# One row of score shifts for each image, heads stacked on the partitions, and the three-tile sums cut in two

## The diff under test

The shift is computed once for each image instead of once for each pair, from 64 keys (32 of either neighbour) which are loaded into a tile of their own; both pairs use the same row. A second running maximum, that of the reciprocals, makes the repetition with exact maxima also cover denominators under 1e-6. The eight heads of the 64 x 64 matrix are stacked in two halves on 128 partitions, so that four products of 128 rows take the place of eight of 64. VectorE's sum of three tiles is made in two reductions of 384 queries each, one tile apart, and the reads of side products stand between them. The tile numbers of most entries of `plan` are shifted.

```diff
 CHUNK = 384
-SAMPLE = P
+SAMPLE = 64
...
         s_ps = [ps(f"s_ps{b}", [P, 2, 512]) for b in range(2)]
         y_ps = [ps(f"y_ps{b}", [P, 512]) for b in range(2)]
...
         tok_sum, tok_mean, tok_var, log_var, rstd = (sb(n, [P, 2 * NT]) for n in ("tok_sum", "tok_mean", "tok_var", "log_var", "rstd"))
         gram = sb("gram", [P, C])
-        gram_v = sb("gram_v", [C, HEADS * C])
+        gram_v = sb("gram_v", [P, HEADS // 2 * C])
         mix_m = sb("mix_m", [P, P])
...
         KEYS = sample or CHUNK
-        score_units = [("score", tuple((t, 0) for t in range(u, min(u + 4, KT)))) for u in range(0, KT, 4)] if sample else \
+        TILES = KT // 3
+        score_units = [("score", tuple((t, 0) for t in range(u, u + TILES))) for u in range(0, KT, TILES)] if sample else \
                       [("score", ((t, c),)) for t in range(KT) for c in range(chunks)]
         row_units = [("row", ())]
         shift_units = score_units + row_units
         UNITS = len(shift_units)
+        SHIFT_AT = (74, 80, 86, 92)
         plan = []
-        for j in range(2):
-            for u, (kind, what) in enumerate(shift_units):
-                plan.append((j * PAIR_TILES + 9 + 32 * u // UNITS, kind, (1 - j, u, what), "v"))
-
-        IN_AT, SUM_AT, CENTRE_AT, SQUARE_AT = (15, 63), (20, 68), (22, 70), (27, 76)
-        VAR_AT, RSTD_AT, NORM_AT, BACK_AT = (34, 83), (39, 88), (42, 93), (46, 98)
+        if sample:
+            plan += [(SHIFT_AT[u], kind, (0, u, what), "v") for u, (kind, what) in enumerate(shift_units)]
+        else:
+            for j in range(2):
+                for u, (kind, what) in enumerate(shift_units):
+                    plan.append((j * PAIR_TILES + 9 + 32 * u // UNITS, kind, (1 - j, u, what), "v"))
+
+        IN_AT, SUM_AT, CENTRE_AT, SQUARE_AT = (15, 65), (22, 72), (24, 74), (28, 78)
+        VAR_AT, RSTD_AT, NORM_AT, BACK_AT = (34, 84), (38, 89), (42, 94), (49, 98)
         for r in range(2):
             plan += [(IN_AT[r] + 2 * i, "in", (r, i), "a") for i in range(NT // 3)]
             plan += [(BACK_AT[r] + 2 * i, "back", (r, i), "a") for i in range(NT // 3)]
-        plan += [(46, "gram", (), "v"), (49, "gram_v", (), "a"), (52, "mix", (), "v")]
-        plan += [(57 + 2 * c, "mixed", (c,), "v") for c in range(NCH)]
+        plan += [(48, "gram", (), "v"), (51, "gram_v", (), "a"), (55, "mix", (), "v")]
+        plan += [(58 + 2 * c, "mixed", (c,), "v") for c in range(NCH)]
         plan += [(104 + 2 * c, "logits", (c,), "v") for c in range(COLS // 2 // LCH)]
         plan.sort(key=lambda x: x[0])
...
+            def load_sample(first, second):
+
+                for g, ki in enumerate((first, second)):
+                    keys = slice(g * (sample // 2), (g + 1) * (sample // 2))
+                    for r, part in enumerate(("qk_hi", "qk_lo", "qk_hi")):
+                        sp.dma_start(k_sample[r * CI:(r + 1) * CI, keys],
+                                     a[part][ki, 0, CI:2 * CI, 0:sample // 2]).then_inc(sample_in, 16)
+
             def store_row(j, casts):
-                sp.wait_ge(rows_cast, casts)
-                sp.dma_start(q[j][3 * CI:3 * CI + 1, :].rearrange("o (t i) -> o t i", i=P), rows[j][:, :]).then_inc(row_in[j], 16)
+                if casts is not None:
+                    sp.wait_ge(rows_cast, casts)
+                sp.dma_start(q[j][3 * CI:3 * CI + 1, :].rearrange("o (t i) -> o t i", i=P),
+                             rows[0 if sample else j][:, :]).then_inc(row_in[j], 16)
             load_pair(0, 0, 0)
             for tile, name in ((ident16, "ident16"), (w_k, "w_k"), (w_q, "w_q"), (b_z, "b_z"), (w_z, "w_z"),
...
+                if sample:
+
+                    store_row(1, None)
                 load_feat(n)
-                store_row(1, n * 2 + 2)
+                if not sample:
+                    store_row(1, n * 2 + 2)
                 sp.wait_ge(pv_done, n * IMG_TILES + (PAIR_TILES + RING))
...
+                    load_sample(image, next_image if after is None else after)
                 sp.wait_ge(read_v, n * L_V + (UNITS + upto("mixed")))
                 sp.dma_start(t_all[:, image, :], t_now[:, :]).then_inc(t_saved, 16)
-                store_row(0, n * 2 + 3)
+                store_row(0, n + 2 if sample else n * 2 + 3)
                 store_stage3(n, image, n * L_V + (UNITS + L_V), n * L_A + L_A)
                 if after is not None:
                     sp.wait_ge(pv_done, n * IMG_TILES + (2 * PAIR_TILES + RING))
                     load_pair(1, next_image, after)
+            if sample:
...
                     last = nc.tensor.matmul(bank[:, i * KEYS:(i + 1) * KEYS], q[j][0:3 * CI, t * P:(t + 1) * P],
-                                            k[j][0:3 * CI, c * KEYS:(c + 1) * KEYS], start=True, stop=True)
+                                            k_sample[:, :] if sample else k[j][0:3 * CI, c * KEYS:(c + 1) * KEYS],
+                                            start=True, stop=True)
             elif kind == "row":
                 last = nc.tensor.matmul(bank[0:KT, 0:P], shift[what[0]][:, :], ident16[:, :], start=True, stop=True)
...
                 pe.wait_ge(read_v, n * L_V + (UNITS + upto("gram")))
-                last = nc.tensor.matmul(bank[0:C, :], gram[:, :], w_v2[:, :], start=True, stop=True)
+                for g in range(2):
+                    last = nc.tensor.matmul(bank[g * C:(g + 1) * C, 0:HALF_HEADS], gram[:, :],
+                                            w_v2[:, g * HALF_HEADS:(g + 1) * HALF_HEADS],
+                                            start=True, stop=True, skip_group_check=True)
             elif kind == "mix":
                 pe.wait_ge(read_a, n * L_A + upto_a("gram_v"))
-                for h in range(HEADS):
+                for h in range(HEADS // 2):
                     last = nc.tensor.matmul(bank[:, 0:C], qk_t[:, h, :], gram_v[:, h * C:(h + 1) * C],
-                                            start=h == 0, stop=h == HEADS - 1)
+                                            start=h == 0, stop=h == HEADS // 2 - 1)
             elif kind == "mixed":
                 c, = what
                 pe.wait_ge(mix_copied, n * 2 + 2)
...
-                last = nc.tensor.matmul(y_ps[0][0:C, h * C:(h + 1) * C], w_k[:, h, :], w_q[:, h, :], start=True, stop=True)
+                g, at = divmod(h, HEADS // 2)
+                last = nc.tensor.matmul(y_ps[0][g * C:(g + 1) * C, at * C:(at + 1) * C], w_k[:, h, :], w_q[:, h, :],
+                                        start=True, stop=True, skip_group_check=True)
             last.then_inc(qk_t_ready, 1)
             pe.wait_ge(consts_set, SETUP)
...
                         pe.wait_ge(row_in[1 - j], n * 16 + (j + 2) * 16)
+                        if sample and j == 0:
+                            pe.wait_ge(loaded[1], (n + 1) * LOAD)
                     scores(j if tp < PAIR_TILES - 2 else 1 - j, (tp + 2) % PAIR_TILES)
                     for i, unit in enumerate(plan):
                         if unit[0] == t:
                             if unit[1] == "score" and unit[2][1] == 0:
                                 pe.wait_ge(loaded[1 - j], (n + 1 + j) * LOAD)
+                                if sample:
+                                    pe.wait_ge(sample_in, n * SAMPLE_LOAD + 2 * SAMPLE_LOAD)
                             if unit[1] == "row" and unit[2][1] == len(score_units):
-                                pe.wait_ge(shift_set, n * 2 + (j + 2))
+                                pe.wait_ge(shift_set, n + 2 if sample else n * 2 + (j + 2))
                             wait_bank(pe, n, i)
                             unit_products(pe, n, unit, bank_of(i))
...
                 shifts(dve, kind, (0, u, what), u_ps[u % 2], u + 1, 16)
+            def sum_three(n, done, half):
+
+                low, cols = done % 2 * BATCH, slice(half * HALF, (half + 1) * HALF)
+                dve.wait_ge(exp_done, n * IMG_TILES + (done + 1) * 2 * BATCH - 1)
+                dve.wait_ge(den_done, n * SBS + (done // BATCHES + 2))
+                last = nc.vector.tensor_reduce(acc_v[done % BATCHES][:, cols],
+                                               probs_v[:, low:low + BATCH, cols].rearrange("p r i -> p i r"),
+                                               AX.X, ALU.add)
+                if half:
+                    last.then_inc(sum_v, 1)
+
             def normalise(n, sbi):
...
                 dve.wait_ge(recip_done, n * SBS + (sbi + 1))
+                if worst is not None:
+                    dve.wait_ge(worst_i_done, n * SBS + (sbi + 1))
+                    nc.vector.tensor_tensor(worst_inverse[:, :], worst_inverse[:, :], recip[:, :], ALU.max).then_inc(worst_i_done, 1)
                 if j == 0:
                     nc.vector.tensor_tensor(y_sum[:, s, :], bank[:, 0:QG], recip[:, :], ALU.mult).then_inc(y_done, 1)
...
                             read_by_vector(dve, n, i)
-                    if t % (2 * BATCH) == 2 * BATCH - 1:
```

(47 more changed lines are left out.)

## The computation

```python
# 16 images, 64 channels, 48 x 48 = 2304 pixels; CI = 32
q, k, v = proj(features, Wq, bq), proj(features, Wk, bk), proj(features, Wv, bv)   # [16, 2304, 32]
kb, vb = k and v of the image before (image 0: its own); ka, va = of the image after (the last: its own)
def attend(kk, vv):
    f = einsum('nqd,nkd->nqk', q, kk)
    y = einsum('nqk,nkd->nqd', softmax(f, axis=-1), vv)
    return einsum('nqd,cd->nqc', y, Wz) + bz
x = attend(kb, vb) + attend(ka, va) + features
t = x as tokens
xn = layernorm(t)                        # over the 64 channels
K, Q, V = per head (8 heads) of xn;  t = t + sum over heads of Q (K^T V)     # = xn times one 64 x 64 matrix
t = t + expert layer on layernorm(t): token softmax per expert, top 8 tokens of 32 experts, GELU, scatter-add
```

## Where the time went without the edit

| | |
|---|---|
| time, median of 3 runs | 2165.85 us (2163.38 to 2167.11) |
| the profiled execution | 2161.14 us, its span 2159.4 us |
| TensorE busy | 1926.6 us, 89% |
| VectorE busy | 1493.2 us, 69% |
| ScalarE busy | 1543.5 us, 71% |
| GpSimd busy | 1525.4 us, 71% |

### Profiler output for the unedited kernel

How to read it: one execution, slowest core, us unless ns; L and a number is a source line. 1 busy time by engine, 2 the same in 40 slices (tenths; PEclk the granted TensorE clock), 3 DMA queues, 4 the chain that set the end, 5 groups by cost and what they waited for, 6 DMA issues and landing times. The chain is left out here.

```text
span 2159.4 us, 87147 instructions
## 1 busy us (share of the span) xinstructions
PE 1926.6 (89%) x34968; PEld 1104.9 (51%) x34968; DVE 1493.2 (69%) x1332; ACT 1543.5 (71%) x2243; POOL 1525.4 (71%) x818
## 2 busy tenths in 40 slices
PE   8499999999999999999999999989999999999666
PEld 4255555555555555555555555555555555555343
DVE  5467767676768677676767677767767676768654
ACT  6377777777777777777777777777877777777330
POOL 0077877777888878787778788877877787878210
PEclk9799999999999999999999999999999999999678
DMA  9701111111110111111111110111111111110365
GB/s 263 234 14 35 53 35 53 35 53 35 42 35 32 35 36 53 35 53 35 53 35 42 35 46 22 46 42 35 53 35 53 35 53 36 42 33 33 132 254 177
DMA packets 51121, 132.77 MB, mean 61 GB/s; under 512 B 10827, under 2 KB 11723, under 8 KB 49931
## 3 DMA queue, kind: packets, MB, share of 16 engines
q1 hardware_dynamic: 50459, 125.86, 19.0%
q10 hardware_dynamic: 240, 0.88, 0.1%
HBM read 77.89 MB, written 38.63 MB: 54 GB/s over the span
## 5 line engine op out<-in xcount | busy, mean ns | idle before, releaser
L619 POOL TENSOR_TENSOR sampled_acc_g<-sampled_acc_g,sampled_probs_g 128x768 f32<-128x768 f32 x672 | 1259.5, 1874 | 205.9 <-ACT sampled_probs_g L574 171.0
L768 DVE TENSOR_REDUCE sampled_acc_v<-sampled_probs_v 128x768 f32<-128x2304 f32 x288 | 809.0, 2809 | 274.3 <-PE sampled_y_ps L466 264.7
L445 PE MATMUL sampled_s_ps<-sampled_q,sampled_k 97*32 97x384 f16 x13840 | 900.0, 335 | 78.4 <-ACT sampled_probs_g L574 60.8
L574 ACT ACTIVATE sampled_probs_g<-sampled_s_ps 128x768 f32<-128x768 f32 x864 | 701.3, 812 | 210.7 <-PE sampled_s_ps L445 182.0
L574 ACT ACTIVATE sampled_probs_v<-sampled_s_ps 128x768 f32<-128x768 f32 x864 | 699.5, 810 | 175.9 <-PE sampled_s_ps L445 144.8
L445 PEld LDWEIGHTS sampled_s_ps<-sampled_q,sampled_k 97*32 97x32 f16 x13840 | 320.0, 97 | 403.4 <-ACT sampled_probs_g L574 199.3
L522 PE MATMUL sampled_y_ps<-sampled_probs_g,sampled_v 128*32 128x192 f32 x6912 | 452.2, 335 | 0.0
L522 PE MATMUL sampled_y_ps<-sampled_probs_v,sampled_v 128*32 128x192 f32 x6912 | 451.8, 336 | 0.0
L619 POOL TENSOR_TENSOR sampled_acc_g<-sampled_probs_g 128x768 f32<-128x768 f32 x96 | 175.3, 1826 | 192.4 <-ACT sampled_probs_g L574 192.4
L522 PEld LDWEIGHTS sampled_y_ps<-sampled_probs_g,sampled_v 128*32 128x32 f32 x6912 | 199.2, 112 | 123.6 <-issue 56.8
L522 PEld LDWEIGHTS sampled_y_ps<-sampled_probs_v,sampled_v 128*32 128x32 f32 x6912 | 199.0, 112 | 102.4 <-issue 29.8
(11 more groups left out here) (157 smaller groups left out, 1436.3 us busy)
## 6 DMA issues: line engine op xcount, KB each, us to landing
t_all<-sampled_t_now SPq DMA_DIRECT2D x17, 576.0 KB, 3.3
sampled_q<-qk_hi SPq DMA_DIRECT2D x66, 144.0 KB, 2.7
sampled_k<-qk_hi SPq DMA_DIRECT2D x66, 144.0 KB, 3.2
sampled_v<-v_scr SPq DMA_DIRECT2D x33, 288.0 KB, 3.8
x_in<-in_x SPq DMA_DIRECT2D x32, 288.0 KB, 4.5
sampled_feat<-in_x SPq DMA_DIRECT2D x32, 288.0 KB, 4.3
x_tok_scr<-sampled_x_tok SPq DMA_DIRECT2D x16, 576.0 KB, 4.9
out<-sampled_f_later SPq DMA_DIRECT2D x32, 288.0 KB, 4.3
```

The costliest lines, as they stand in the source:

```text
L445: last = nc.tensor.matmul(s_ps[t % 2][g * CI:(g + 1) * CI, b, 0:HALF], k[j][:, kt * P + g * CI:kt * P + (g + 1) * CI], q[j][:, cols], star ...
L574: nc.scalar.activation(probs_of(t).rearrange("p (b i) -> p b i", b=2), s_ps[t % 2][:, :, 0:HALF], ACT.Exp).then_inc(exp_done, 1)
L619: nc.gpsimd.tensor_tensor(acc[:, :], first, probs_of(t), ALU.add).then_inc(add_g, 2 if kt == 3 else 1)
L768: nc.vector.tensor_reduce(acc_v[done % BATCHES][:, :], probs_v[:, low:low + BATCH, :].rearrange("p r i -> p i r"), AX.X, ALU.add).then_inc ...
```

## Timing with the edit

Run time went up by 4.1%.

The changed kernel takes 2254.07 us (median of 4 runs, 2250.08 to 2257.24), the kernel before 2166.48 us beside it: a ratio of 1.0406, 95% interval 1.0382 to 1.0429. It is slower by 88 us. The profiled execution's span is 2245.6 us.

The account below looks back on a forecast made before the run. The prediction took TensorE to bound the attention stage. Savings of 66 us work, 40 us waits for VectorE and 15 us waits for ScalarE sum to 121 us: 2166 - 121 = 2045 us, range 2005 to 2090 us.

Parts of the forecast that it names:

- VectorE does more small pieces, but has room: On VectorE in the attention stage: more small instructions fit, since it is busy 259.23 of 360 us; no cost was counted.
- TensorE as the bound: In the attention stage, TensorE sets the time; work or waits taken off it should nearly all come off the end.
- 66 us of removed side products: On TensorE: shift products 38, row transposes 4, products for the 64 x 64 matrix 16 and the product before 8 us.
- the estimated 80 ns: TensorE's remaining shift products, 64 columns instead of 128: 80 ns each instead of 105, leaving 24 of 62.6 us, saving 38.
- the products of the 64 x 64 matrix: On TensorE: four products instead of eight halve 31.9 us, the product before halves 17.2 us; savings 16 + 8 us.
- The 93% busy share of TensorE: In a steady attention stretch of 360 us TensorE is busy 334.43 us, taken to show that it bounds the stage.
- 40 us back of the 57 us: TensorE's waits at back-transposes (41.2 us) and finished-image transposes (15.4 us): later tiles and freer VectorE reads return 40 us.
- VectorE's reads no longer queue behind a whole three-tile sum: On VectorE: with sums cut in halves, reads wait less; one reason for the 40 us of TensorE's waits expected back.
- The 15 us expected from the waits for ScalarE's exponentials of odd tiles: Score products on TensorE: perhaps a quarter of 60.6 us waiting for ScalarE goes, as some follow from the same stalls.
- The rival: Side work crowded between tiles 74 and 98 delays VectorE's half sums, stalling ScalarE and TensorE: 2245 us; chance of slower 0.03.

## Review

### Why the prediction was wrong

**The main cause.** As a guard the change adds one VectorE instruction per block of queries: a running maximum of the reciprocals, 128 x 192 numbers, both inputs in SBUF, 97 times; below it is called the update. With it the kernel takes 2254 us, without it 2062 us; added alone to the kernel before it makes 2339 out of 2165 us. The prediction forecast 2045 us and gave this instruction no term at all. That is the step that failed: "VectorE does more small pieces, but has room". VectorE's busy share of about 70% is an average; behind the denominators TensorE waits for the end of a chain of VectorE instructions, and there was no room on it.

**Why so small an instruction costs 192 us.** It takes 1001 ns on average. The running maximum of the denominators, of the same shape but with one input in PSUM, takes 344 ns. The difference is GpSimd: 84 of the 97 updates are long, and each of these ends 0.21 to 0.22 us after the end of one of GpSimd's additions, which take 1.87 us. The delay puts the next instruction with two SBUF inputs, the sum of y, behind another addition: it takes 1558 ns, against 595 ns without the update and 689 ns in the kernel before. With the second extreme taken as the minimum of the denominators, read from PSUM at the same place, the price was 44 instead of 192 us, so about three quarters are this collision. The Trainium skill, "SBUF — State Buffer", section "Who interferes with whom", says that a VectorE instruction with two SBUF inputs contends with a GpSimd instruction that reads SBUF, and that one with at most one SBUF input does not, outside of certain fast modes. The trace agrees: 357 to 2039 ns with two inputs in SBUF, 353 to 356 ns with one.

The delays then show on TensorE. Its standstills at the output products (`y_sum` with `w_z`) came to 80.1 us instead of 4.4 us without the update, those at the gram products, the first that use the normalised tokens, to 50.5 us instead of 19.1 us. In all it stood idle for 127 us more of the attention stage. Many of the standstills are followed by a few microseconds at the lower clock level, those at the gram products all 16, those at the output products 20 of 47. The stage was at half clock for 174.5 us with the update and for 43.6 us without; the half of the difference, 65 us, is an estimate of what that cost.

**TensorE as the bound, and its work.** The prediction held that less work and fewer waits on TensorE come off the end, and they did in the main: it summed 66 us of removed side products, the rows give 119.1 - 49.9 = 69 us, and the kernel without the update gains 103 us over the one before. That the two sums lie so near is partly luck. A shift product with 64 columns cost 18.0 / 306, or 59 ns, and not the estimated 80 ns, so the shift products saved 45 instead of 38 us; the products of the 64 x 64 matrix saved 21 instead of 24 us. The 93% busy share of TensorE was a weaker proof than it was taken for. In a stretch of the changed kernel without side products ScalarE starts an exponential of 0.81 us every 0.74 us (eight starts from 1260.17 to 1265.38 us), with no wait between them, while TensorE's two groups of matmuls for each tile, 0.51 and 0.50 us, overlap. There both engines look busy, and no run settles which of them sets the pace.

**The waits.** The prediction expected 40 us back of the 57 us in which TensorE waited for the tokens' normalisation and at the transposes of the finished image. In the changed kernel none came, 50.5 + 14.7 = 65 us; without the update 19.1 us are left of 56.6, 37 us back. The list was rearranged as assumed, and the late VectorE undid it. One of the reasons given, that VectorE's reads no longer queue behind a whole three-tile sum, is not borne out: with whole sums and no update this wait was 18.9 us. The 15 us expected from the waits for ScalarE's exponentials of odd tiles did not come in either case, 60.6 us before and 61.9 us without the update, and other waits grew, so that all of TensorE's idle time fell by 22 us only. A term that the prediction did not have, less time at half clock, 43.6 instead of 85.7 us, gave about 21 us: 69 + 22 + 21 = 112 us by this account, 103 us measured. So it is in part luck, too, that the kernel without the update, at 2062 us, lies in the predicted range.

**The rival.** As the strongest way to end slower the prediction named shift reads and half sums crowded late in the image, which would keep ScalarE waiting for buffers, at 2245 us. The time was near, the mechanism was another. With whole sums instead of halves the kernel took 2246 us, and with the crowded list and the halves but no update 2062 us. In the changed kernel ScalarE waited for VectorE's sums of the probabilities for 1.3 us in all.

**The halves of the sums.** Cutting VectorE's three-tile sums in two neither helped nor hurt much: 2254 against 2246 us with the update, 2062 against 2064 us without.

### What to carry to other kernels

Price every instruction that a diff adds, also a guard that has nothing to do with its aim, on the chain where it stands and not by the busy share of its engine. While GpSimd adds in SBUF all the time, give a VectorE instruction on that chain one input in PSUM where the same number is there (the minimum of the denominators in PSUM says the same as the maximum of their reciprocals), or the delay can repeat at the next instruction with two SBUF inputs: with the PSUM input the instruction cost 44 us here instead of 192 us. Moving such an instruction behind the most urgent result helped little, as the same engine had other urgent ones to follow: 39 of 192 us.

### What was not expected of the hardware

- Two instructions of VectorE with two SBUF inputs, 0.3 us apart, lined up with GpSimd's additions: both ended about 0.2 us after an addition ended, in each of the 48 blocks in which both were long. The sum of y had a median of 470 ns without the instruction ahead of it and 1582 ns with it. GpSimd, with 97 more instructions contending, kept its mean of 1878 ns (1874 before). It paid where the update began together with an addition: twelve times, about 0.2 us each. Its longest additions, 2829 ns, are not the update's doing; the kernel before has them too (2832 ns), while VectorE normalises the tokens.
- A standstill of TensorE of only 2.18 us was followed by a stretch at the lower clock. Such stretches number 48 in the attention stage, against 23 in the kernel before and 10 without the instruction; 20 of the 48 follow standstills at the output products, 16 those at the gram products, the others a wait of the score products. By the estimate above about a third of the price of the instruction, 65 of 192 us, is this.
